# Four sets of spare rows for the unfilled slots, and row adds that wait by the overlap flag alone

**Profile.** One profiled execution on the slowest core, in us unless ns is written; L12 is line 12 of the kernel. 1 busy time (PEld: TensorE's weight loads), 2 busy tenths in 40 slices (PEclk: granted clock), 3 DMA queues, 4 the chain that ended last, 5 costly groups with the idle time before them and its releaser, 6 DMA issues.

```text
span 845.2 us, 25125 instructions
## 1 busy us (share of the span) xinstructions
PE 747.0 (88%) x5315; PEld 462.2 (55%) x5409; DVE 573.9 (68%) x2049; ACT 441.5 (52%) x1116; POOL 527.0 (62%) x454
## 2 busy tenths in 40 slices
PE   5699999955677889999999999999999999999991
PEld 4456556542234555556665666656666656656650
DVE  8568888879885656676667566766667566666650
ACT  3567777746952444544455444544455455444430
POOL 1568888860013476667666676677677766767762
PEclk9899999975557999999999999999999999999996
DMA  6613322220007779989999999989999999898873
GB/s 214 201 63 103 115 102 98 107 102 14 1 12 214 166 160 230 220 201 223 232 225 208 248 217 210 208 200 246 225 210 220 235 233 209 199 247 163 152 146 50
DMA packets 84708, 144.37 MB, mean 171 GB/s; under 512 B 8864, under 2 KB 41632, under 8 KB 84672
## 3 DMA queue, kind: packets, MB, share of 16 engines
q0 software_dynamic: 38272, 97.20, 53.3%
q1 hardware_dynamic: 46400, 46.76, 17.4%
HBM read 94.32 MB, written 49.61 MB: 170 GB/s over the span
## 4 chain that ended last, share of the span: by engine, by line
PE 50%; issue 6%; DMA 4%; ACT 2%; DVE 1%; DVEq 1%; ACTq 1%; POOL 1%; POOLq 0%
PE bank L657 27%; PE bank L766 6%; PE bank L798 4%; DMA out_rows<-cstage,s_i 3%; PE bank L802 3%; PE bank L799 3%; PE bank L801 3%; PE bank L787 2%; PE bank L797 2%; ACT wsp L558 2%; DMA xg<-table,g_i 1%; POOL out_rows L467 1%; DVEq L317 1%; DVE wsp L1135 0%; DVE guT L1158 0%
## 5 line engine op out<-in xcount | busy, mean ns | idle before, releaser
L467 POOL DMA_INDIRECT out_rows<-cstage,s_i x148 | 240.1, 1622 | 137.5 <-ACT s_i L566 54.5
L657 PE MATMUL bank<-wsp,xT 128*128 x1776 | 315.1, 328 | 6.3 <-issue 5.5
L657 PEld LDWEIGHTS bank<-wsp,xT 128*128 128x128 f16 x1776 | 168.4, 98 | 104.5 <-issue 9.7
L454 POOL DMA_INDIRECT xg<-table,g_i x152 | 152.2, 1002 | 116.3 <-DVE g_i L1128 59.4
L1169 DVE SCALAR_TENSOR_TENSOR th<-sil,gw,bank 128x192 f32<-128x192 f32 x148 | 61.2, 413 | 188.2 <-ACT sil L573 181.2
L573 ACT ACTIVATE sil<-bank 128x192 f32<-128x192 f32 x148 | 48.3, 326 | 164.0 <-PE bank L657 159.1
L578 ACT ACTIVATE guhl<-th 128x192 bf16<-128x192 f32 x148 | 53.6, 362 | 109.5 <-DVE th L1169 109.5
L1142 DVE COPY xT<-bank 128x1024 f16<-128x1024 f16 x150 | 102.5, 684 | 9.8 <-PE bank L766 9.8
L565 ACT ACTIVATE cstage<-bank 128x512 f32<-128x512 f32 x148 | 87.1, 589 | 33.5 <-PE bank L802 33.5
L766 PE MATMUL bank<-id_h,xg 128*128 128x128 f16 x1200 | 92.6, 221 | 13.4 <-DMA xg<-table,g_i 13.4
L1135 DVE TENSOR_TENSOR wsp<-wst,wsp (+1 forms) x160 | 99.1, 684 | 0.1
(11 more groups left out here) (228 smaller groups left out, 1051.7 us busy)
## 6 DMA issues: line engine op xcount, KB each, us to landing
wst<-in_L_ffn_w SPq DMA_DIRECT2D x32, 384.0 KB
wst<-in_L_ffn_v SPq DMA_DIRECT2D x32, 384.0 KB
wst<-in_L_ffn_w SPq DMA_DIRECT2D x32, 256.0 KB
wst<-in_L_ffn_w SPq DMA_DIRECT2D x64, 128.0 KB
cstage<-in_ctx SPq DMA_DIRECT2D x4, 1024.0 KB, 6.3
xg<-table,g_i POOLq DMA_INDIRECT x152
out_rows<-cstage,s_i POOLq DMA_INDIRECT x148
xg<-in_x,x_from POOLq DMA_INDIRECT x22, 3.8
```

Source lines behind the costliest of these rows:

```text
L454: pool.indirect_dma_start(hrow_w[:, r], None, table, bass.IndirectOffsetOnAxis(ap=g_i[:, r:r + 1], axis=0))\
L467: pool.indirect_dma_start(out, bass.IndirectOffsetOnAxis(ap=s_i[:, r:r + 1], axis=0), ysb[:, r], None, compute_op=ALU.add).then_inc(s_add[ ...
L657: mm_ = pe.matmul(dst, lhs[:, (part * KD + k) * P:(part * KD + k + 1) * P], weights(w, k), start=first and k == 0 and (part, w) == (0, 0), ...
```

**Old kernel.**

- median of 3 runs: 847.76 us (846.42 to 848.93)
- the profiled execution, its own time: 846.99 us
- its span: 845.2 us
- mean granted TensorE clock: 0.932
- PE busy: 747.0 us (88%)
- DVE busy: 573.9 us (68%)
- POOL busy: 527.0 us (62%)
- ACT busy: 441.5 us (52%)
- row adds of L467: 148, 240.1 us in all, mean 1622 ns
- row gathers of L454: 152, 152.2 us in all, mean 1002 ns
- bytes moved by DMA: 144.37 MB, mean 171 GB/s

**Computes.**

```python
x = x + tanh(g_xattn) * xattn(layernorm(x), itok, ctx, ctx, ctx)   # 4 experts, chosen by the token's id
x = x + tanh(g_ffn)   * moe(layernorm(x), wg, w1, v1, w2)          # 32 experts, top 8

def moe(x, wg, w1, v1, w2):
    scores = softmax(x @ wg.T)
    weights, idx = top_k(scores, 8)
    weights = weights / sum(weights)
    order = argsort(idx.reshape(-1))              # rows sorted by expert
    xs = x[t_s]
    h = silu(ragged_dot(xs, w1)) * ragged_dot(xs, v1)    # F = 192
    ys = ragged_dot(h, w2)
    return zeros.at[t_s].add(ys * w_s[:, None])
```

**Change tried.** Unfilled slots now point to one of four sets of 128 spare rows, chosen by the tile's number modulo 4, in `table` and in `out`. A larger iota makes their numbers. The zero fill of `table` becomes four DMAs of SyncE's queue. The fill of `out` becomes four DMAs that GpSimd issues, each signalling one of the four add semaphores, so that every count of those semaphores is one higher, and the special case of the first tiles goes away. The flag of a tile no longer has the term for tiles behind the last real one.

```diff
--- before.py
+++ after.py
@@ -41,7 +41,7 @@
 SORT_RING = 4
 M_PEEL = 12
 IOTA = max(ML, P)
-NR = T + P
+NR = T + 4 * P
 ROW = 2 * D + 2 * E
 GU = 2 * F
 WEXP = KD * GU + 2 * D
@@ -99,7 +99,8 @@
         iota_h = sb("iota_h", [P, IOTA], FP16)
         part_i = sb("part_i", [P, 1], I32)
         part_f = sb("part_f", [P, 1])
-        spare_row = sb("spare_row", [P, 1])
+        spare_i = sb("spare_i", [P, ML], I32)
+        spare = sb("spare", [P, ML])
         own_id = sb("own_id", [P, TP])
         own_i = sb("own_i", [P, TP], I32)
         id_f = sb("id_f", [P, P])
@@ -344,8 +345,9 @@
                     sp.dma_start(wg_sb[:, :], wg).then_inc(s_wgin, 16)
 
                     sp.wait_ge(s_zero, 1)
-                    sp.dma_start(table[T:NR, :], zero_row[:, :]).then_inc(s_zeroed, 16)
-                    sp.dma_start(out[T:NR], zero_row[:, 0:D].bitcast(F32)).then_inc(s_zeroed, 16)
+                    for r in range(4):
+                        rows = slice(T + r * P, T + (r + 1) * P)
+                        sp.dma_start(table[rows, :], zero_row[:, :]).then_inc(s_zeroed, 16)
 
             def weights(e, stage):
                 st13 = wst[:, stage, 0:KD * GU].rearrange("p (k n) -> p k n", k=KD)
@@ -374,7 +376,13 @@
             pool.iota(iota_i[:, :], [[1, IOTA]], base=0, channel_multiplier=0).then_inc(s_iota, 1)
             pool.iota(part_i[:, :], [[1, 1]], base=0, channel_multiplier=1).then_inc(s_iota, 1)
             pool.iota(own_i[:, :], [[1, TP]], base=1, channel_multiplier=TP).then_inc(s_iota, 1)
+
+            pool.iota(spare_i[:, :], [[0, ML // 4], [P, 4]], base=T + 1, channel_multiplier=1).then_inc(s_iota, 1)
             pool.memset(zero_row[:, :], 0).then_inc(s_zero, 1)
+
+            pool.wait_ge(s_zero, 1)
+            for r in range(4):
+                pool.dma_start(out[T + r * P:T + (r + 1) * P], zero_row[:, 0:D].bitcast(F32)).then_inc(s_add[r], 16)
             def rstd(t, looped):
 
                 if looped or in_x(t.plus(2)):
@@ -435,7 +443,7 @@
 
             pool.wait_ge(s_xready, 1)
 
-            pool.wait_ge(s_zeroed, 32)
+            pool.wait_ge(s_zeroed, 64)
             for t in range(-4, XT + 5):
                 step(At(None, t), X_PEEL <= t < X_PEEL + X_LOOP * X_RING)
 
@@ -459,16 +467,17 @@
                 r = t.mod(4)
                 for back in (3, 2, 1):
                     v = t.plus(-back)
-                    if t.i is not None or v.n >= 4:
-                        pool.wait_ge(s_add[v.mod(4)], (v.uses(4) + (1 if back == 3 else wait)) * 16)
-                    elif v.n >= 0:
-                        pool.wait_ge(s_add[v.n], 16)
+                    if t.i is not None or v.n >= 0:
+                        pool.wait_ge(s_add[v.mod(4)], (v.uses(4) + 1 + (1 if back == 3 else wait)) * 16)
                 hold(pool, s_si, t.plus(1).n)
                 pool.indirect_dma_start(out, bass.IndirectOffsetOnAxis(ap=s_i[:, r:r + 1], axis=0), ysb[:, r], None,
                                         compute_op=ALU.add).then_inc(s_add[r], 16)
 
             for t in range(4):
                 gather_h(At(None, t))
+
+            for r in range(4):
+                pool.wait_ge(s_add[r], 16)
 
             def m_step(t, word, k):
                 gather_h(t.plus(4))
@@ -480,7 +489,7 @@
             for back in (3, 2, 1):
                 add_rows(end.plus(-back), field(word, 3 - back))
             for r in range(4):
-                hold(pool, s_add[r], end.plus(r).uses(4) * 16)
+                hold(pool, s_add[r], end.plus(r).uses(4) * 16 + 16)
 
                 hold(pool, s_hrow[r], end.plus(r + 4).uses(4) * 16)
 
@@ -561,7 +570,7 @@
                 act.wait_ge(s_md, t.plus(1).n)
 
                 if t.i is not None or t.n >= 4:
-                    act.wait_ge(s_add[t.mod(4)], t.uses(4) * 16)
+                    act.wait_ge(s_add[t.mod(4)], t.uses(4) * 16 + 16)
                 act.activation(ysb[:, t.mod(4)], py[t.mod(2)][:, :], ACT.Copy).then_inc(s_y, 1)
                 act.activation(s_i[:, t.mod(4):t.mod(4) + 1], m_row[:, dyn(t.n, 1)], ACT.Copy).then_inc(s_si, 1)
 
@@ -832,7 +841,7 @@
                 dve.wait_ge(sem_, done[0])
 
 
-            dve.wait_ge(s_iota, 3)
+            dve.wait_ge(s_iota, 4)
             s = s_xs
             dve.memset(ones[:, :], 1.0)
             dve.memset(power[:, :], -0.5)
@@ -843,7 +852,7 @@
             dve.tensor_copy(own_id[:, :], own_i[:, :])
             dve.tensor_copy(part_f[:, :], part_i[:, :])
             alone(s, dve.tensor_copy(iota_f[:, :], iota_i[:, :]))
-            dve.tensor_scalar(spare_row[:, :], part_f[:, :], float(T + 1), None, ALU.add)
+            dve.tensor_copy(spare[:, :], spare_i[:, :])
             for m, op in ((id_f, ALU.is_equal), (id_h, ALU.is_equal), (id_b, ALU.is_equal), (before, ALU.is_gt)):
                 ins = dve.tensor_scalar(m[:, :], iota_f[:, 0:P], part_f[:, 0:1], None, op)
             ins.then_inc(s_const, 1)
@@ -928,7 +937,7 @@
 
             def unfilled(s, ids, fix, rows, n):
 
-                alone(s, dve.tensor_scalar(fix[:, :], ids[:, :], 0.5, spare_row[:, 0:1], ALU.is_lt, ALU.mult))
+                alone(s, dve.scalar_tensor_tensor(fix[:, :], ids[:, :], 0.5, spare[:, 0:n], ALU.is_lt, ALU.mult))
                 return dve.scalar_tensor_tensor(rows[:, :], ids[:, :], -1.0, fix[:, :], ALU.add, ALU.add)
 
             alone(s, unfilled(s, x_list, x_fix, x_to, XL))
@@ -1083,7 +1092,7 @@
 
                 dve.memset(t_waits[:, 0:3], 0)
                 dve.wait_ge(s_eclash, 1)
-                dve.scalar_tensor_tensor(t_wait[:, :], iota_f[0:1, 0:ML], tiles, py[0][0:1, 0:ML], ALU.is_ge, ALU.max)
+                dve.tensor_copy(t_wait[:, :], py[0][0:1, 0:ML])
 
                 dve.tensor_copy(t_expi[:, :], t_exp[0:1, :])
                 alone(s, dve.tensor_scalar(t_flag[:, :], t_exp[0:1, :], E - 1.5, None, ALU.is_lt))
```

**Effect.** The edit saved 1.5% of the run time.

| | before | changed |
|---|---|---|
| median | 847.09 us (846.30 to 848.93) | 834.07 us (832.55 to 836.69) |
| ratio | | 0.9849, 95% interval 0.983 to 0.9867 |
| span of the profiled execution | 845.2 us | 830.7 us |
| mean granted TensorE clock | 0.932 | 0.943 |
| bytes moved by DMA | 144.37 MB | 145.99 MB |

The change saves 13.0 us by the medians, 1.5%. The forecast was 838.9 us with a range down to 834.5: the direction was right, the size was not. The forecast started from a median before of 847.76 us, which a fourth run moved to 847.09.

What follows compares the result with a forecast made beforehand. The prediction took TensorE, 97% busy in mid-run, to bound the third stage, so only end, head and start counted: 847.8 - 6.9 - 5.0 + 3.0 = 838.9 us, range 834.5 to 843.5.

Steps and rivals of the forecast that it cites:

- the end: Last three adds of the third stage: without waits on the add before, the last goes out 6.9 us earlier.
- the head: First adds of the third stage wait one for another, so gathers come late; 5.0 us less expected without it.
- the start: Kernel start: larger zero fills charged 2.7 us and the larger iota 0.3 us, together 3.0 us more.
- The discount for busy DMA engines: Head of the third stage: of 6.1 us lost only 5 taken back, since DMA engines are 0.97 busy in the second stretch.

**Why the prediction was wrong in size: a start priced too high, a head priced too low.**

**The main cause.** The kernel became 13.0 us faster (847.09 to 834.07 us) because two groups of row adds no longer wait for the add ahead of them to land. With both kinds of wait put back, and the four sets of spare rows and the larger fills kept, the kernel took 848.60 us, 1.0011 of the time before (0.9989 to 1.0034). With the waits of the empty last tiles alone put back it took 839.46 us, with those of the first tiles alone 842.37 us. The spread of the spare rows over four sets alone gave no time that these runs can show; it is there so that an add that does not wait for the two ahead of it shares no spare row with them, which no run here puts to the test.

**Which steps failed.** The forecast was a saving of 8.9 us (6.9 at the end, 5.0 at the head of the third stage, less 3.0 for the start), and 13.0 were measured. Two terms were mis-sized: the head gave 7.1 to 7.8 us and not 5.0, and the start cost about 0.9 us and not 3.0. The path through the start was another one, too: the prediction charged the fills to the context loads that TensorE waits for, but it was the first gather of rows that waited for the fills, and it had slack. The end gave 0.4 to 1.5 us less than forecast. Another 0.7 us of the distance in time is the median before, 847.09 us where the sum began at 847.8.

**The end: forecast 6.9 us less, measured 5.4 to 6.5 in the traces; the mechanism was right.** The prediction read that the last two adds were released by the landing of the add before and belonged to empty tiles. Before, the last add went out 13.91 us after the fourth from last. Now it is 8.50 us in the profiled run, and 7.43 to 7.44 us in three other kernels with the same free end. With the waits of the two empty tiles alone put back the time rose by 5.4 us, from 834.07 to 839.46. The prediction put the last adds 2.2 us apart. In the three other kernels they are 2.58 and 2.20 us apart, so there it was 0.4 us too hopeful. In the profiled run they are 2.57 and 3.27 us apart, since the last add had to wait for its data, the product of the last tile, which ran at half pace, 0.43 us between matmuls where it was 0.22 before:

```profile
817.60 0.60 PE L806 MATMUL bank<-wsp,guT 128*128 x1 [0.88 <-DVE guT L1167]
817.99 0.63 PE L807 MATMUL bank<-wsp,guT 128*128 x1
818.42 0.63 PE L808 MATMUL bank<-wsp,guT 128*128 x1
```

The granted clock in the stretch from 816 to 821 us is 0.66, between its two levels of 1.2 and 2.4 GHz; before the fall TensorE had idled 1.19 us and 0.88 us, waiting for VectorE's copies. This fall is why that run shows 1.07 us less gain at the end than the three other kernels; they idled as long at these places and kept 0.22 us, so these gaps alone do not bring the fall. The Trainium skill ("TensorE: Matmul & The Clock Gate", the section "Wait — 56ns, not 53.3ns?") gives 426.7 ns from start to start for 512 columns on the cold array and 215.7 ns on the warm one; the rows agree with both.

**The head: forecast 5.0 us less, measured 7.1 to 7.8; this term was too small.** The prediction counted the matmuls that TensorE fell behind in two fixed stretches, 45 or 6.1 us, and took 1.1 us off because the DMA engines were 0.97 busy in the second one. That count came out low in part because matmul records are missing: in the trace of the kernel with both waits put back, which has 5408 of them where the one of before has 5315, the same stretches are 49 matmuls short of its mid-run pace (327 in 50 us against 751 in 100 us), 6.5 us. Counted by the adds, none of which is missing, the loss is larger again. From add 0 to add 144 the kernel took 549.09 us before and takes 541.33 now; it took 548.38 us with all waits put back, and 552.44 us with the waits of the first tiles alone put back, in the slowest of that kernel's runs. In the four profiled kernels with a free head it was 541.05 to 541.33 us, nearly the same each time. So the head is worth 7.1 to 7.8 us by the traces. The 0.7 us between these two may come from the granted clock, which was 0.92 from 301 to 323 us in the kernel before and 1.00 in the kernel with all waits put back; that was not tested. The times alone give a wider answer: the waits of the first tiles put back cost 8.3 us by the medians, 6.0 us by the ratios, and 9.1 us where the end's waits are in place too.

The discount for busy DMA engines was not borne out: the same bytes are moved, only sooner. In the stretch from 273 to 301 us the DMA share rose from 0.69 to 0.91, and in the next one it fell from 0.97 to 0.90. The old waits had put the adds and gathers off and then sent them in a burst, in which one gather was on the chain of waits for 8.70 us:

```profile
272.93 4.90 DMA out_rows<-cstage,s_i
278.68 2.89 DMA out_rows<-cstage,s_i
284.33 3.32 DMA out_rows<-cstage,s_i
290.84 2.87 DMA out_rows<-cstage,s_i
297.62 4.89 DMA out_rows<-cstage,s_i
312.51 8.70 DMA xg<-table,g_i
```

These are pieces of the chain of waits of the kernel before, in the head of its third stage: start, us, what. They are all its landings, with its longest piece, the gather. Five landings of adds stand in it, though no engine reads what an add wrote. They are there because the gather of the next tile stands behind the add in GpSimd's program. From the first add to 330 us TensorE waited 5.5 us for gathers before, and not at all after; with the waits of the first tiles put back it was 8.9 us.

**The start: forecast 3.0 us more, measured about 1; in proportion this term was the furthest off.** The prediction took 1.6 MB more of fills at 400 GB/s, 4.1 us, and let only a third of it vanish in gaps. The kernel with both waits put back prices the start: 0.9 us, with an interval from 0.9 us less to 2.9 us more. The first add of the third stage, at 272.93 us before, comes at 271.60, 272.90, 273.46, 275.22 and 275.88 us in the five runs with these fills, 0.9 us later on average. Two things in the traces can have hidden the rest; neither was measured by itself. First, the DMA engines had run at 180 and 72 GB/s in two slices of 1.5 us, between the second and the third context load, and these slices now carry 404 GB/s: (404 - 180 + 404 - 72) GB/s times 1.5 us is 0.83 MB, half of the fills. Second, what came late had slack. The first gather of rows now waits for the fills and goes out 2.7 us later:

```profile
15.66 1.17 POOL L393 DMA_INDIRECT xg<-in_x,x_from  x1 [13.82 <-DVEq L935]
```

```profile
18.37 1.04 POOL L401 DMA_INDIRECT xg<-in_x,x_from  x1 [13.22 <-DMA table<-zero_row]
```

The first row is of before, the second of the changed kernel. Before, VectorE turned to the gathered rows only at 20.60 us, without a wait, since it was busy with the contexts until then. Now it waits 0.4 to 3.1 us for them, by run, and the first product comes at 31.03 to 33.03 us instead of 30.55. Yet the profiled run came out 1.3 us ahead of before at the first add. Its granted clock happened to be full for the first products (2.54 us for a group that took 4.22 before), which left it 0.6 us ahead at the first gather of the third stage, and from 262 to 273 us its clock was 1.00 where it was 0.95 before. Of the four other runs with these fills one had 2.76 us for the first products, and at 0.86 from 262 to 273 us it lost the lead again; three had 4.30 to 4.82 us. That part is luck of the run and no gain of the change.

**The slack is small, and now used up.** With 2.2 MB more of fills the kernel took 841.99 us, 7.7 us more by the ratios, where 2.2 MB at 410 GB/s are 5.3 us. The first gather then went out at 24.14 us, and VectorE waited 9.8 us for its rows behind fills and contexts. The first product came at 39.97 us, 8.0 us behind the average of the five runs with the smaller fills, so the whole of the cost stands ahead of it. The Trainium skill ("DMA: Bandwidth & Descriptors", the section "Queues, rings and completion order") says that each DMA engine takes turns between the queue rows that have work for it, and takes the descriptors of one ring in order. The traces agree in two points: context loads issued on SyncE's queue behind the fills come late (TensorE waited 10.0 us for them with the doubled fills; it had waited 6.0 us before and 4.9 us with the change, so the first 1.6 MB did not show there), and the sum of all queues stays flat at 399 to 425 GB/s while the doubled fills run.

**What stays open.** How the 1 us of the start divides between the fills and the larger iota was not settled. With the iota taken off VectorE's path the counts came 0.4 us earlier and the first product no earlier, in a single run whose first gather landed 2 us later for no reason that the profile shows; the kernel with both waits put back, with the iota in its old place, had the same late landing. And the two terms measured one at a time against the kernel with both waits, 6.2 and 9.1 us, add up to 15.3 us, more than the 13.0 of the whole; the spread of single runs, 4 us in one kernel and 7 in another, covers this, and the traces' 7.8 and 6.5 us add up to 14.3 less 1 for the start.

**What to carry to other kernels.**

A wait in an engine's program delays everything behind it: price a wait on an add by the gather that stands after it, and count what is lost from an event that is recorded once for each tile, by its distance from the first one. A chain of landings at the very end costs whole landings, here 5.6 to 5.7 us from one add to the next against 2.2 to 3.3 us without the wait. And price added transfers by what uses the delayed data first: up to the slack they are nearly free, beyond it they cost more than their own time.

**What was not expected of the hardware.**

Plain zero fills at the start have no single price. 1.6 MB more cost about 1 us, and the next 2.2 MB cost 7.7 us, more than the 5.3 us in which the engines move them. Also, the half pace of TensorE can hit the very last product: after idle times of only 1.19 and 0.88 us it ran at 0.43 us per matmul in one run, and after the same idle times at 0.22 us in the runs of three other kernels with the same end.
